# Order of the work around the last convolution: sums, weight loads and the rows of heads 8 and 9

### Which function is being tuned?

```python
mask = (jnp.arange(L) < length[:, None])              # per batch
y = irfft(rfft(x * mask, 2 * L) * rfft(k, 2 * L))[..., :L]   # causal convolution, one k per head
x = x + (y + x * mask * D[:, None]) * mask
gate = x @ W_gate.T + lora(x, A_gate, B_gate)         # lora: rank 16, tables chosen per batch
up   = x @ W_up.T   + lora(x, A_up, B_up)
act  = silu(gate) * up                                # F = 2752 columns
x = x + act @ W_down.T + lora(act, A_down, B_down)
```

### Which lines change?

The loads of pieces 0 to 3 are now issued behind the rows of pair 6 (heads 12 and 13), those of pieces 4 to 9 behind those of pair 7. Pair 4 (heads 8 and 9) joins the pairs whose rows are half loaded and half copied; the first of the two homes at the end of the early region gets the wider raw rows, which begin 32 columns earlier. On ScalarE and VectorE the splits of the pieces stand later, and on ScalarE the first split of the adapter tables (`a_hi(0)`) moves behind all ten pieces.

```diff
-LOADED_AFTER = {1: (0, 1), 5: (2, 3), 6: (4, 5), 7: (6, 7, 8, 9)}
+LOADED_AFTER = {6: (0, 1, 2, 3), 7: (4, 5, 6, 7, 8, 9)}
-SHIFTED = [1, 2, 3, 6, 7]
+SHIFTED = [1, 2, 3, 4, 6, 7]
-        def toeplitz_home(region, more=0):
-            at = region.skip((2 * TW + more) * 4)
+        def toeplitz_home(region, more=0, overhang=0):
+            at = region.skip((2 * TW + more - overhang) * 4)
-        for i in range(2):
-            toeplitz_home(early)
+        toeplitz_home(early, SHIFT, SHIFT)
+        toeplitz_home(early)
@@ ScalarE
-            piece_hi(0)
             store_k(EARLY)
             tt_hi(2)
-            piece_hi(1)
             xs_hi(1, slice(0, 1))
             tt_hi(3)
             xs_hi(1, slice(1, 2))
@@
             tt_hi(6)
             x_hi(0)
+            tt_hi(7)
+            x_hi(1)
+            piece_hi(0)
+            piece_hi(1)
+            x_hi(2)
             piece_hi(2)
-            tt_hi(7)
             piece_hi(3)
-            x_hi(1)
-            piece_hi(4)
-            piece_hi(5)
-            x_hi(2)
-            piece_hi(6)
-            piece_hi(7)
-            a_hi(0)
             x_hi(3)
             x_hi(4)
-            piece_hi(8)
-            piece_hi(9)
+            for i in range(4, SLOTS):
+                piece_hi(i)
+            a_hi(0)
@@ VectorE
             k_out(EARLY)
-            piece_lo(0)
             tt_lo(2)
@@
             tt_lo(4)
-            piece_lo(1)
             evacuate(2)
@@
             evacuate(4)
-            piece_lo(2)
             tt_lo(7)
             evacuate(5)
-            piece_lo(3)
             x_lo(1)
-            piece_lo(4)
+            piece_lo(0)
+            piece_lo(1)
             evacuate(6)
-            piece_lo(5)
             x_lo(2)
-            piece_lo(6)
-            piece_lo(7)
+            piece_lo(2)
             evacuate(7, slice(0, AHEAD))
             evacuate(7, slice(AHEAD, C))
             x_lo(3)
             x_lo(4)
-            piece_lo(8)
-            piece_lo(9)
+            for i in range(3, SLOTS):
+                piece_lo(i)
```

### Where does the old version spend its time?

The page is one execution under the profiler, slowest core; times in us unless marked ns, Lnnn a source line. Parts: engine busy times, 40 slices in busy tenths (PEclk is TensorE's granted clock), DMA queues, the critical chain, the costliest instruction groups (busy, mean ns, idle before and its releaser), DMA issues.

```text
span 292.9 us, 3546 instructions; the slowest of 8 cores (288.2 to 292.9 us)
## 1 busy us (share of the span) xinstructions
PE 271.9 (93%) x1369; PEld 232.2 (79%) x1369; DVE 170.1 (58%) x285; ACT 143.5 (49%) x210; POOL 71.0 (24%) x76
## 2 busy tenths in 40 slices
PE   0189999969999999999999999999999999999995
PEld 0168999969888888888888888888888888888884
DVE  5897786789344686856754765386447433332012
ACT  8677835594306574654742753474446223321001
POOL 3705775612100657008201800300000000020000
PEclk9999999979889999889988998899999999999999
DMA  3758699439925677957975795584675444541004
GB/s 78 226 89 198 148 206 281 169 95 258 332 86 162 193 247 257 272 164 212 294 185 181 209 295 171 156 275 155 205 215 176 159 168 143 174 133 54 0 0 143
DMA packets 17792, 52.47 MB, mean 179 GB/s; under 512 B 3520, under 2 KB 5712, under 8 KB 17648
## 3 DMA queue, kind: packets, MB, share of 16 engines
q1 hardware_dynamic: 13280, 40.26, 46.0%
q0 software_dynamic: 3648, 11.67, 14.1%
q10 hardware_dynamic: 848, 0.33, 0.4%
HBM read 51.13 MB, written 1.12 MB: 178 GB/s over the span
## 4 chain that ended last, share of the span: by engine, by line
PE 78%; DMA 6%; ACT 4%; DVE 3%; SPq 3%; issue 1%; DVEq 0%
PE banks L595 76%; DMA ttraw<-k_pad 5%; PE banks L721 2%; DMA k_pad<-ksb 2%; SPq L488 2%; DVE tt L1124 1%; ACT tt L824 1%; SPq L468 1%; ACT ttraw L824 1%; ACT agsplit L824 1%; PE banks L728 1%; ACT hi L824 1%; ACT xhi L824 0%; DVE k L1080 0%; DVE ksb L1110 0%
## 5 line engine op out<-in xcount | busy, mean ns | idle before, releaser
L1124 DVE TENSOR_TENSOR lo<-raw,hi 128x1024 fp32r<-128x1024 f32 (+1 forms) x82 | 94.1, 1158 | 72.7 <-ACT hi L824 72.2
L824 ACT ACTIVATE hi<-raw 128x1024 fp32r<-128x1024 f32 (+1 forms) x82 | 81.5, 1005 | 87.6 <-DMA raw<-wg 36.9
L595 PE MATMUL banks<-hi,xhi 128*128 128x512 f32 (+1 forms) x176 | 72.1, 410 | 2.8 <-ACT xhi L824 2.8
L595 PE MATMUL banks<-lo,xhi 128*128 128x512 f32 (+1 forms) x176 | 71.0, 403 | 0.0
L595 PE MATMUL banks<-hi,xlo 128*128 128x512 f32 (+1 forms) x176 | 49.6, 402 | 0.0
L595 PEld LDWEIGHTS banks<-hi,xhi 128*128 128x128 f32 x176 | 35.4, 201 | 9.1 <-ACT xhi L824 2.9
L595 PEld LDWEIGHTS banks<-lo,xhi 128*128 128x128 f32 x176 | 35.5, 201 | 6.2
L595 PEld LDWEIGHTS banks<-hi,xlo 128*128 128x128 f32 x176 | 35.0, 199 | 6.7
L595 PE MATMUL banks<-hi,acthi 128*128 128x512 f32 x88 | 36.5, 415 | 0.0
L595 PE MATMUL banks<-xs,tt 128*128 128x256 f32 (+11 forms) x256 | 34.2, 294 | 1.5 <-DVE tt L1124 0.9
L595 PEld LDWEIGHTS banks<-xs,tt 128*128 128x128 f32 x256 | 33.1, 190 | 3.1 <-issue 1.9
(11 more groups left out here) (149 smaller groups left out, 292.8 us busy)
## 6 DMA issues: line engine op xcount, KB each, us to landing
raw<-wg SPq DMA_DIRECT2D x40, 512.0 KB
raw<-wd SPq DMA_DIRECT2D x22, 512.0 KB
raw<-wg SPq DMA_DIRECT2D x8, 192.0 KB
ttraw<-k_pad SPq DMA_DIRECT2D x10, 140.0 KB
ttraw<-k_pad SPq DMA_DIRECT2D x4, 272.0 KB
xr<-xr SPq DMA_DIRECT2D x4, 256.0 KB, 5.4
xt<-xt SPq DMA_DIRECT2D x1, 1024.0 KB, 8.5
out<-silu SPq DMA_DIRECT2D x4, 128.0 KB, 1.9
```

Of the source, the lines that this page charges most:

```text
L595: return nc.tensor.matmul(out, w, x, start=start, stop=stop, skip_group_check=True)
L824: return nc.scalar.activation(out, in_, ACT.Copy)
L1124: return V.tensor_tensor(out, a, b, ALU.subtract)
```

### How long did it take before?

| | |
|---|---|
| time, median of 3 | 296.51 us |
| profiled execution, its own time | 295.12 us |
| its span (core 7, the slowest) | 292.9 us |
| spans of the cores | 288.2 to 292.9 us |
| mean granted clock, cores 0 to 3 | 0.973 (median) |
| mean granted clock, cores 4 to 7 | 0.960 (median) |
| TensorE busy | 271.9 us, 93% |
| VectorE, ScalarE, GpSimd busy | 170.1, 143.5, 71.0 us |
| granted clock of core 7, 63 to 66 us | 0.50 |
| DMA share of core 7, 40 to 52 us | 1.00 to 1.05 |
| TensorE in the chain that ended last | 78% |

### What was predicted before the run?

TensorE's idle gap before the gate products bounds the gain: lists 0.3 to 0.5 us plus transfers about 1.2 us, a start about 1.6 us earlier; 296.5 - 1.5 = 295.0 us, 8 in 10 between 293.5 and 296.8.

### Did it help?

Change in run time: -0.89%.

| | before | after |
|---|---|---|
| time, median of 26 executions each, on one chip | 296.49 us | 293.74 us |
| ratio, undisturbed executions | | 0.9911 (0.9883 to 0.9938) |
| profiled execution: time, span of the slowest core | 295.12, 292.9 us | 292.76, 290.6 us |
| copy of the last rows begins (median core, latest core) | 50.9, 52.2 us | 49.1, 50.2 us |
| last convolution ends (median core) | 58.9 us | 58.1 us |

The change takes 0.9% off: 2.6 us of 296.5, by the interval 1.8 to 3.5. That is faster, as forecast, and more than the 1.5 us of the forecast. "Copy of the last rows" is ScalarE's copy of the second half of the rows of heads 14 and 15; it begins as soon as they land.

A forecast was written before the change was run, and what follows sets the result against it.

The forecast's parts named there:

- What bounds the stretch: TensorE's idle 2.82 us between last convolution and first gate product can be won; VectorE's queue and ScalarE's adapter split fill it.
- The lists: ScalarE's and VectorE's order before the gate products: adapter split moved away, three pieces ahead of the evacuation, gain 0.3 to 0.5 us.
- The transfers: Loads ahead of the last rows: half the rows of heads 8 and 9 saved, 264 KB, about 1.2 us at some 220 GB/s.
- The cap at the adapter split: Behind the gate products: the split's second subtraction would end near 72.4 us, where TensorE, at 74 before, comes 1.6 us earlier.
- The clock: TensorE, 63 to 66 us: a shorter stretch at half clock (0.50) would mostly be given back at the adapter split.
- The way to slower: Extra copy for heads 8 and 9 (1.11 us) and bunched transfers come too late for convolution and adapter products: 297.8 us; slower 0.12.

### Why the forecast had the direction and little over half of the size

The main cause of the measured 2.6 us (1.8 to 3.5): the rows of heads 14 and 15, for which the last convolution and everything in VectorE's list behind it wait, land earlier, in the median core 50.9 to 49.1 us, and the adapter split no longer stands between the last sums and the gate products. TensorE starts the gate products at 59.5 instead of 61.8 us in the median core, and never waits again behind that. It took both the half rows of heads 8 and 9 and the later loads: each taken out of the change left a gain of 0.5 to 0.6% of 1.0% on the same chip. And it took the new place of the adapter split: put back alone, it left 0.3% (on another chip).

**What bounds the stretch: right.** The forecast said that TensorE's idle 2.8 us ahead of the gate products is what can be won, and that it is filled by VectorE's list behind the last rows and by the adapter split on ScalarE. From landing to start it was 10.9 us before and 10.35 after in every core whose rows land late.

**The lists, 0.3 to 0.5 us: right, slightly low.** 0.54 us from landing to start in the trace, all of it from ScalarE: from the end of the Toeplitz subtraction to the last evacuation VectorE took 5.86 us before and 5.86 after, as forecast. With the new lists alone the kernel took 0.9973 (0.9944 to 1.0002) of the time before, 0.8 us less by the middle. But the split cannot be priced by itself: with everything else changed and the split put back, late cores took 11.37 us from landing to start, 1.0 more, since in the new order ScalarE reaches the split 0.5 us later.

**The transfers, 1.2 us: this step failed in size.** The forecast read "two pieces fewer, but pieces 0 and 1 moved into the stretch", called that even and was left with the 264 KB of heads 8 and 9. The median core's rows came 1.8 us earlier in the first pair of profiles, and 3.0 us earlier in the second. The half rows did about what was forecast: taken out of the change they cost 1.1 us (0.9940 against 0.9903). The later loads, priced at nothing, cost 1.4 us when taken out (0.9951 against 0.9903). The intervals of these three ratios touch, but both differences are clear of nothing (at least 0.2 and 0.3 us). The bytes issued since the last filter store are the same in both, so the count of bytes in that stretch was not the whole account. What differs is that two pieces had been loaded at 19.6 us, when the transfers of core 7 were busy for 1.01 of the window from 20 to 24 us (0.43 after), and that two had stood ahead of the rows of heads 12 and 13. Which of the two places holds up the rows was not tried and stays open. About 0.4 us of the 1.8 comes ahead of the stretch: the last store of the filter was issued at 28.5 us instead of 28.9.

**One core was priced, the slowest of eight counts.** With the half rows alone the mean core gained 1.5 us and the slowest 0.3: some cores got their rows at 46 us, others at 51. The late cores are the ones that set the time, and these come forward with the later loads: the rows of the latest core landed at 51.5 to 53.0 us in the five profiles without them and at 50.0 to 51.4 in the six with them. This is the likely reason why the half rows brought 0.3 us alone (0.9989) and 1.1 on top of the rest. Whether the parts bring more together than their sum is not shown: half rows alone and loads with lists (0.9956) sum to 1.6 us on one chip, and the whole brought 2.8 and 3.5 on two others, but where the whole ran beside the change less one part, 0.8 us for the lists (from another chip), 0.6 for the half rows and 0.9 for the loads sum to 2.3 of the 2.8, within the noise.

**The cap at the adapter split: not reached.** The forecast put the end of its second subtraction at 72.4 us and let TensorE, which it had at 74 us before, run into it. It ended at 71.6 us in the median core, and TensorE came to the adapter products at 74.6, in the earliest core at 73.7. There was no wait, so nothing was given back there. The 74 was a misreading: before, TensorE came to these products at 77.9 us on the core that was priced, so the cap lay 4 us further off than was said.

**The clock: given back on one chip, but by another way than forecast.** Around the end of the idle time (from 1.6 us ahead of the first gate product to 1.6 behind it) TensorE's granted clock, in most cores, falls to 0.50 for about 3.4 us. In the first pair of profiles all eight cores had such a stretch before and three after. Core 0, first before and then after (windows in us, busy time of each engine; the last three columns are granted clock, DMA share, GB/s):

```profile
62.00:67.00 5.00, 4.27 (x15) 4.27 (x16) 4.17 (x8) 4.93 (x8) 0.00 (x0) 0.66 0.22 62
67.00:72.00 5.00, 5.00 (x30) 5.00 (x30) 5.00 (x4) 1.75 (x3) 0.00 (x0) 1.00 0.86 237
72.00:88.00 16.00, 16.00 (x75) 13.70 (x74) 8.10 (x11) 4.20 (x4) 2.64 (x2) 0.88 0.73 240
```

```profile
62.00:67.00 5.00, 5.00 (x31) 5.00 (x30) 4.20 (x7) 5.00 (x7) 0.00 (x0) 1.00 0.84 224
67.00:72.00 5.00, 5.00 (x24) 4.48 (x23) 5.00 (x4) 4.93 (x5) 3.68 (x2) 0.86 0.98 292
```

The stretch at 0.50 is gone, but the one at 0.81 begins at 68 us instead of 72.5. Over the whole span the cores lost 10.5 us of full clock on average before and 10.5 after (the sum of 1 - granted clock over windows of 8 us). So the gain of this chip is the earlier start. The Trainium skill, "TensorE: Matmul & The Clock Gate", part 1, knows this level: a peak-current limit that takes a whole die to 13/16 of the clock when three of its cores run dense matmuls. The level agrees with the 0.81 here; that a whole die has it together does not: in the changed kernel the first stretch at 0.81 lasted 11.9 us on cores 0 and 1 and 10.6 us on cores 2 and 3 of the same die.

In the profiles of the other chips 0.81 does not appear, and there the stretch at 0.50 is a plain loss: from the start of the gate products to the end a core took 221.5 to 222.4 us without one (once 223.0), 223.0 to 223.9 with one and 224.3 to 225.4 with two in a row. The kernel before had 11 such stretches over its eight cores there, the change 3 and 5 in its two profiles. That is the likely reason why the change took off 3.5 us on one of them, where the start came 2.7 us earlier; it was not isolated by a run of its own.

**The way to slower did not come.** The extra copy for heads 8 and 9 (1.11 us on ScalarE) delayed no convolution: TensorE ran the last seven in one piece from 28.28 to 57.94 us on the slowest core, and with no pause above 0.2 us on the others. In a later profile of the change one core did pause within the convolution, for up to 0.9 us at a time near 46 us, and ended it 4 us and more behind the others; the rows it needed had been split by 42.2 us, so they were not what it waited for.

### What carries over to other kernels?

Where the slowest of several cores sets the time, read when the critical transfer lands on every core and price the change on the latest; a step that helps the mean core may leave the time as it was. Where a transfer behind others is what the stretch waits for, count also what was issued well before the stretch, and not only the bytes directly ahead. A wait that a timeline puts down to one engine (here ScalarE's 1.9 us split) may hide a second chain nearly as long: here removing it brings 0.5 us from landing to start. And what a piece of work costs depends on what stands ahead of it: put back into the new order, where it starts 0.5 us later, the same split costs 1.0.

### What did the runs show of the hardware?

The same program on the same data took 296.5 us on one chip and 289.2 to 289.4 on three others; the first grants 0.81 of the clock for long stretches (mean clock 0.955 to 0.976), the others do not (0.986 and more in the profiles).

Whether an idle stretch of TensorE is followed by 3.4 us at half clock is not settled by its length alone. Over the eleven profiles, eight cores each, the gate products saw it on 6 of 25 cores that had idled 0.93 or 0.94 us, on 6 of 15 from 1.0 to 1.6 us, on 21 of 29 from 1.7 to 2.3 us and on all 19 from 2.6 us. So a shorter idle time saves more than its own length on average, and differently on each core.

The cores of one chip, with the same program, got the same rows up to 5.7 us apart with the half rows alone (45.7 and 51.5 us) and 7.2 us apart in the change without the later loads (45.8 and 53.0 us). A DMA share near 1.0 is no fixed rate: from 36 to 40 us, when by the order of the queue mostly Toeplitz rows moved, the cores of the kernel before moved 163 to 234 GB/s at a share of 0.93 to 1.08, and from 48 to 52 us, when the last rows and the weights behind them did, 244 to 372 at 1.00 to 1.05.
